# Turning the row maxima in a latent-attention kernel: an fp32r product with eight weight columns, placed ahead of P.V, for an fp32 transpose behind it

## The chip, the cores and the metric

The kernel runs on one core of a Trainium2 chip. The metric is the device time of one execution in microseconds. The core has a matrix engine (TensorE, PE in the rows; its weight loads are PEld), a vector engine (VectorE, DVE), a scalar engine (ScalarE, ACT), GpSimd (POOL) and the SyncE queue (SP), which issues most DMAs. Each runs its own instructions in order and they meet through semaphores.

## The reference, cut to what matters

Six layers in a row work on 2048 tokens of 512 features: three dense ones (the effective weight of the first and third is W plus a sum of low-rank updates, the second has a block mask), a gated feed-forward layer, a latent attention with 128 heads, and the feed-forward layer again. Each has a layer norm in front and a residual around it. The change lies in the attention alone:

```python
c_q, c_kv = x @ Wq_down, x @ Wkv_down                     # 64 latent values each
q_c, k_c, v_c = c_q @ Wq_up, c_kv @ Wk_up, c_kv @ Wv_up   # 4 values a head
q_r, k_r = x @ Wq_rope, x @ Wk_rope                       # 64 a head; 64 for all heads
scores = (q_c . k_c + q_r . k_r) / sqrt(68)
out = softmax(scores) @ v_c                               # 8 sequences of 256 tokens
out = out.reshape(b, s, 512) @ Wo
```

## The kernel before, in words

Values of 32 bits are split into a high part (fp32r, a rounded form of fp32) and a low part, the rest, and a product is made of three fp32r products: high.high, low.high and high.low. `split_products` (lines 54 to 56) issues them; so the lines L54, L55 and L56 of the profile are those of every split product.

The attention stage takes units. A unit is a pair of heads and a group of 512 tokens, two sequences of 256. There are 64 pairs and 4 groups, so 256 units. The stage is a software pipeline of steps: in step k, unit k has its rope queries made, unit k-1 its maxima found, unit k-2 its maxima turned and negated, unit k-3 its scores made, units k-3 and k-4 their exponentials, and in every second step (k even) the two units k-5 and k-6 together are multiplied with the values (P.V). Eight steps make a turn (`TURN`), which is the body of a loop; two turns ahead of the loop and two behind it are written out. A step is described for each engine by a function (`pe_step`, `act_step`, `dve_step`, `pool_step`, `sync_step`); the order of the lines in it is the order of that engine's queue, and nothing else orders the work but the semaphores. `active(i, k, lag)` says whether unit k - lag exists, and `wait_unit` waits for that unit's share of a semaphore.

`pe_step`, for TensorE, has in this order: two groups of products for the maxima of unit k-1 (`maxima(0)`, `maxima(1)`, line L1246; two products of 256 columns each, with 72 rows and 128 columns of weights); the first half of the queries, six products of 512 columns; in even steps P.V (L1281), 32 products with 32 columns of weights and 256 columns streamed, whose outputs go to four strips of 32 partitions in turn; the turning of the maxima (L1290); the other two groups of maxima products; the second half of the queries; and the scores (L1308 and L1309), eight products of 512 columns.

The maxima: VectorE reduces each 128x512 block of score estimates to two values a partition (L1359), so a unit has eight values in each of 128 partitions, the tile `MXS`. TensorE turns this 128x8 tile to 8x128 by a transpose against the identity, into `TR`. `TR` is a corner of the PSUM tile `ST[0]` that later takes the scores, so the transpose waits for the first exponential of unit k-4 to have read it, and the scores wait for the negation to have read `TR`. VectorE negates `TR` and adds a constant (L1378, `NM`), and a DMA writes the result as a row into the query tile, so that the scores come out shifted. VectorE's order in a step is: reductions 0 and 1, in even steps the copy of P.V's sum (L1374), the negation, reductions 2 and 3, and the low parts of the queries.

GpSimd makes the low part of the exponentials (L1178), on which P.V waits (`p_low`), and splits the values and the rope weights. Ahead of the stage, `project_pool` splits the first rope weights, sets rows of `K1` to one (L737, semaphore `ones`) and clears the value tiles.

Of the kernel before, what the change touches and what calls it, by code (L numbers as in the profile page):

```python
# [58 lines left out]
def build(nc, x, wT, mwT, maskT, a_er, b_er, coef, scal, bias, ffw, wdown, wqu, wku, wvu, wrope, wo, out):  # L59
    ctx = ExitStack()  # L60
    with ctx:
# [3 lines left out]
        def sbuf(stack, name, shape, dt):  # L65
            return stack.enter_context(nc.sbuf_tensor(name, shape, dt))
# [65 lines left out]
        X1 = sbuf(set_b, "X1", [P, G, 2, GW], F32R)  # L132
        OSB = sbuf(set_b, "OSB", [P, 2, S], F32)
        VR = sbuf(set_b, "VR", [P, 2 * GT, 2, HD], F32)
        MXS = sbuf(set_b, "MXS", [P, 2, 8], F32)
        NM = sbuf(set_b, "NM", [8, 2, P], F32R)
        sbuf(set_b, "b_gap", [P, 176], F32)
        XAH = sbuf(set_b, "XAH", [P, DC, TOK], F32R)
        XAL = sbuf(set_b, "XAL", [P, DC, TOK], F32R)
        K1 = sbuf(set_b, "K1", [P, TOK], F32R)  # L140
# [581 lines left out]
        def project_pool(pool):  # L722
            pool.wait_ge(sp1["w_loaded"], 16 * 7)
            nc.gpsimd.tensor_scalar(b_wdh[:, :, :], b_wd[:, :].rearrange("p (c n) -> p c n", c=DC), 1.0, 1.0, ALU.mult,
                                    ALU.mult).then_inc(sp1["wd_high"], 1)
            for n in range(3):
                nc.gpsimd.tensor_scalar(b_uph[n], b_up[n], 1.0, 1.0, ALU.mult, ALU.mult).then_inc(sp1["up_high"], 1)
            for g in range(1, G):
                inverse_root(pool, sb, g)
                for n in range(GT * g, GT * (g + 1)):  # L730
                    pool.wait_ge(sb["stats"], g + 1)
                    pool.wait_ge(sb["transposed"], n - 1)
                    nc.gpsimd.tensor_scalar(b_xn[:, n % 2, :], X[:, n, :], rstd[:, n % GT:n % GT + 1],
                                            nbias[:, n % GT:n % GT + 1], ALU.mult, ALU.add).then_inc(sb["normed"], 1)
            split_rope(pool, 0, 0, 0, 0)
            pool.wait_ge(m["wr_low"], 1)
            nc.gpsimd.memset(K1[ROPE:96, :].bitcast(F32), 1.0).then_inc(m["ones"], 1)  # L737
            pool.wait_ge(m["ones"], 1)
            nc.gpsimd.memset(VST[:, :, :, :], 0.0).then_inc(m["vst_init"], 1)
            pool.wait_ge(m["vst_init"], 1)  # L740
            nc.gpsimd.memset(values(0, NT)[:, :, :, :, NV], 1.0).then_inc(m["vst_init"], 1)
# [321 lines left out]
        def active(i, k, lag):  # L1063

            return not isinstance(i, int) or 0 <= TURN * i + k - lag < UNITS
# [5 lines left out]
        def wait_unit(eng, s, i, k, lag, per, off):  # L1071

            if active(i, k, lag):
                eng.wait_ge(s, count(i, k, lag, per, off))
# [162 lines left out]
        def pe_step(pe, i, k):  # L1237
            tg, w = k % G, k // G

            def maxima(j):  # L1240
                h, b = j // 2, j % 2
                if j >= 2 or not (isinstance(i, int) and i * TURN + k - 1 == 0):
                    pe.wait_ge(m["maxed"], count(i, k, 1, 4, j - 1))
                t1 = (k - 1) % G
                for q in range(2):
                    last = nc.tensor.matmul(MX[j % 2][:, S * q:S * (q + 1)],  # L1246
                                            X1[0:HI_ROWS, t1, h, S * b + P * q:S * b + P * (q + 1)],
                                            K1[0:HI_ROWS, GW * t1 + S * b:GW * t1 + S * (b + 1)], start=True,
                                            stop=True)
                last.then_inc(m["mx_ps"], 1)  # L1250

            def queries(cs):
                for c in cs:
                    a = P * c
                    last = split_products(nc, QR, WRH[:, w, a:a + P], WRL[:, w, a:a + P],
                                          XAH[:, c, GW * tg:GW * (tg + 1)], XAL[:, c, GW * tg:GW * (tg + 1)], c == 0,
                                          c == DC - 1)
                return last

            if active(i, k, 1):  # L1260
                wait_unit(pe, m["q_high"], i, k, 1, 1, 1)
                wait_dma(pe, ex_in, i, k, 1, 96)
                maxima(0)
                maxima(1)
            if active(i, k, 0):
                if tg == 0:
                    pe.wait_ge(m["wr_low"], i * 2 + (w + 1))
                wait_unit(pe, m["q_low"], i, k, 1, 1, 1)
                queries((0, 1))
            if active(i, k, 5) and k % 2 == 0:  # L1270
                wait_unit(pe, m["p_low"], i, k, 5, 2, 2)
                pe.wait_ge(m["vst"], pairs_of(i, k - 5) * 4)
                if active(i, k, 7):
                    pe.wait_ge(m["pv_out"], pairs_of(i, k - 7))
                for kt in range(2):
                    for half_p in (PH, PL):
                        for h in range(2):
                            for j in range(4):
                                u, b = k - 6 + j // 2, j % 2
                                at = 1024 * b + 512 * kt + S * h  # L1280
                                last = nc.tensor.matmul(PVO[32 * j:32 * (j + 1), :],  # L1281
                                                        value_tile(u % G * GT + 2 * b + kt, h),
                                                        half_p[:, u % G, at:at + S],
                                                        start=(kt == 0 and half_p is PH and h == 0),
                                                        stop=(kt == 1 and half_p is PL and h == 1))
                last.then_inc(m["pv"], 1)
            if active(i, k, 2):
                wait_unit(pe, m["maxed"], i, k, 2, 4, 4)
                wait_unit(pe, m["exps"], i, k, 4, 2, 1)
                nc.tensor.transpose(TR, MXS[:, k % 2, :], ident[:, :]).then_inc(m["max_t"], 1)  # L1290
            if active(i, k, 1):
                maxima(2)
                maxima(3)
            if active(i, k, 0):
                queries((2, 3)).then_inc(m["q_ps"], 1)
            if active(i, k, 3):
                t3 = (k - 3) % G
                wait_dma(pe, row_in, i, k, 3, 16)
                wait_dma(pe, x2_in, i, k, 3, 16)
                wait_unit(pe, m["q_low"], i, k, 3, 1, 1)  # L1300
                wait_unit(pe, m["neg_max"], i, k, 2, 1, 1)
                for b in range(2):
                    wait_unit(pe, m["exps"], i, k, 4, 2, b + 1)
                    qs = slice(S * b, S * (b + 1))
                    for kt in range(2):
                        both = ST[b][:, 512 * kt:512 * (kt + 1)]
                        ks = slice(GW * t3 + S * b + P * kt, GW * t3 + S * b + P * (kt + 1))
                        nc.tensor.matmul(both, K1[0:KROW + 1, ks], X1[0:KROW + 1, t3, :, qs], start=True, stop=False)  # L1308
                        last = nc.tensor.matmul(both, K2[:, ks], X2[:, t3, :, qs], start=False, stop=True)  # L1309
                    last.then_inc(m["scores"], 1)  # L1310
            if tail(i, k, 3):
                pe.wait_ge(o["wo_in"], 64)
                pe.wait_ge(ot_in[0], 32)
                pe.wait_ge(m["maxed"], 4 * UNITS)
                pe.wait_ge(m["q_low"], UNITS)
                out_early(pe, 0, range(GT - 1))
            if tail(i, k, 4):
                pe.wait_ge(ot_in[1], 32)
                pe.wait_ge(m["exps"], 2 * UNITS)
                out_early(pe, 1, range(GT))  # L1320
                pe.wait_ge(m["pv_out"], UNITS // 2)
                out_early(pe, 0, range(GT - 1, GT))
                pe.wait_ge(ot_in[2], 32)
                out_early(pe, 2, range(GT))
# [170 lines left out]
        with nc.Block() as block:  # L1495
            @block.sync
            def _(sp):
                sp.dma_start(WRAW[:, 0, :], wrope[0]).then_inc(m["wraw_loaded"], 16)
                project_sync(sp)
                sp.wait_ge(m["ones"], 1)  # L1500
                steps(sp, sync_step)
                out_sync(sp)

# [21 lines left out]
            @block.tensor  # L1525
            def _(pe):
                project_pe(pe)

                pe.wait_ge(sp1["v_out"], NT)
                pe.wait_ge(sp1["ex_low"], NEX * G)  # L1530
                pe.wait_ge(sp1["k_low"], G)
                steps(pe, pe_step)
                out_pe(pe)

# [54 lines left out]
```

## Time and profile before

| | us |
|---|---|
| median of three runs | 2701.34 (2698.63 to 2703.73) |
| the profiled execution | 2700.9 |
| its span | 2699.1 |
| TensorE busy | 2630.6, 97% |
| GpSimd busy | 1659.1, 61% |
| ScalarE busy | 1602.9, 59% |
| VectorE busy | 1573.4, 58% |
| mean granted TensorE clock | 0.989 of full speed |

The span runs from the first to the last instruction. Busy time is the time in which at least one instruction of that engine is under way; matmuls overlap each other, so a busy TensorE is not one at its peak, and the time that a matmul takes of the queue is the distance from its start to the next one's. The attention stage lies between about 637 and 2277 us of the span.

### The profile page before, as it was taken

The page shows a single profiled execution, that of the slowest core. Times are in us where ns is not written, and L with a number is a line of the kernel's source. Part 1 is how long each engine was busy: PE and PEld are TensorE (multiplying, and loading weights), DVE is VectorE, ACT ScalarE, POOL GpSimd, SP SyncE. Part 2 cuts the span into 40 slices and gives each one's busy share as a digit, 9 for nine tenths or more (in the row PEclk, how much of TensorE's full clock was granted, in tenths as well). Part 3 has the DMA queues.
Part 4 walks back from the last instruction along what each step waited for, and adds up shares of the span by engine and source line. Part 5 has one row for each costly group of instructions (what it writes and reads, how often), then busy time and mean ns, then how long its engine had stood idle before and what let it go on. Part 6 is the DMA issues. An engine that isn't in the chain of part 4 may idle for free.

```text
span 2699.1 us, 54280 instructions
## 1 busy us (share of the span) xinstructions
PE 2630.6 (97%) x16052; PEld 2138.5 (79%) x16052; DVE 1573.4 (58%) x2761; ACT 1602.9 (59%) x1972; POOL 1659.1 (61%) x1464
## 2 busy tenths in 40 slices
PE   7999999987999999999999999999999998899999
PEld 5878888866888888888888888888888886788887
DVE  6772222256677777777777777777777773322222
ACT  2331222145888888888888888888888885121221
POOL 2442000022899999999999999999999996710000
PEclk9999999998999999999999999999999999999999
DMA  3112000025333333333333333333333436510000
GB/s 136 52 54 78 16 16 0 16 100 203 82 95 95 94 93 96 99 87 96 102 87 94 100 88 98 96 89 98 99 87 96 100 91 211 176 34 0 16 16 16
DMA packets 121095, 222.82 MB, mean 83 GB/s; under 512 B 23633, under 2 KB 50257, under 8 KB 120658
## 3 DMA queue, kind: packets, MB, share of 16 engines
q1 hardware_dynamic: 120514, 221.61, 29.7%
q8 instruction: 31, 0.51, 0.1%
q10 hardware_dynamic: 528, 0.52, 0.1%
q14 instruction: 22, 0.18, 0.0%
HBM read 101.45 MB, written 52.43 MB: 57 GB/s over the span
## 4 chain that ended last, share of the span: by engine, by line
PE 75%; ACT 1%; DMA 1%; DVE 1%; POOL 1%; issue 0%; SPq 0%; ACTq 0%; POOLq 0%; DVEq 0%
PE psum L54 14%; PE psum L55 14%; PE psum L56 14%; PE psum L1246 9%; PE psum L1309 9%; PE psum L1308 9%; PE psum L1281 5%; PE psum L1290 1%; PE psum L932 0%; POOL PL L1178 0%; PE psum L362 0%; DMA att_n<-b_xn 0%; DMA XAL<-att_n 0%; ACT XN L354 0%; DMA b_xn<-att 0%
## 5 line engine op out<-in xcount | busy, mean ns | idle before, releaser
L1178 POOL TENSOR_TENSOR PL<-PB,PH 128x1024 f16<-128x1024 f32 x512 | 1088.9, 2147 | 81.9 <-ACT PH L1337 81.9
L1359 DVE TENSOR_REDUCE MXS<-psum 128x2 f32<-128x512 f32 x1024 | 657.2, 682 | 37.7 <-PE psum L1246 11.5
L1337 ACT CAST PH<-PB 128x1024 f16<-128x1024 f32 x512 | 535.9, 1047 | 44.0
L1333 ACT ACTIVATE PB<-psum 128x1024 f32<-128x1024 f32 x512 | 523.0, 1021 | 15.4 <-PE psum L1309 7.5
L54 PE MATMUL psum<-XAH,WRH 128*128 128x512 f32 x1024 | 412.3, 403 | 0.9 <-ACT VA L893 0.7
L1309 PE MATMUL psum<-X,K 128*128 128x512 f32 x1024 | 407.9, 398 | 0.0
L1308 PE MATMUL psum<-X,K 89*128 89x512 f32 x1024 | 406.3, 397 | 0.6 <-DVE NM L1378 0.6
L55 PE MATMUL psum<-XAH,WRL 128*128 128x512 f32 x1024 | 403.5, 394 | 0.0
L56 PE MATMUL psum<-XAL,WRH 128*128 128x512 f32 x1024 | 402.3, 393 | 0.0
L1246 PE MATMUL psum<-K,X 72*128 72x256 f32 x2048 | 350.2, 293 | 11.8 <-DMA X<-exq 5.7
L497 ACT ACTIVATE SG<-psum 128x512 f32<-128x512 f32 x88 | 52.6, 598 | 513.8 <-PE psum L56 513.8
L347 POOL TENSOR_TENSOR rstd<-veps,minus_half 128x4 f32<-128x4 f32 x24 | 26.0, 1082 | 526.5 <-DVE veps L334 524.7
L517 DVE TENSOR_TENSOR HF<-psum,SG 128x512 f32<-128x512 f32 x88 | 60.9, 692 | 482.6 <-ACT SG L497 482.6
L1246 PEld LDWEIGHTS psum<-K,X 72*128 72x128 f32 x2048 | 297.5, 191 | 55.1 <-issue 10.3
L1387 DVE TENSOR_TENSOR X<-psum,X 64x512 fp32r<-64x512 f32 x256 | 174.8, 683 | 198.2 <-ACT X L1346 198.2
L1346 ACT CAST X<-psum 64x512 fp32r<-64x512 f32 x256 | 148.5, 580 | 236.2 <-PE psum L56 236.2
L54 PE MATMUL psum<-XTH,WH 128*128 128x512 f32 x704 | 274.7, 390 | 3.2 <-DVE XTL L384 3.2
L56 PE MATMUL psum<-XTL,WH 128*128 128x512 f32 x704 | 274.6, 390 | 0.0
L55 PE MATMUL psum<-XTH,WL 128*128 128x512 f32 x704 | 274.5, 390 | 0.0
L1308 PEld LDWEIGHTS psum<-X,K 89*128 89x128 f32 x1024 | 195.5, 191 | 45.2 <-issue 1.2
L1309 PEld LDWEIGHTS psum<-X,K 128*128 128x128 f32 x1024 | 194.9, 190 | 45.3
L56 PEld LDWEIGHTS psum<-XAL,WRH 128*128 128x128 f32 x1024 | 193.0, 188 | 44.6
(150 smaller groups left out, 4142.8 us busy)
## 6 DMA issues: line engine op xcount, KB each, us to landing
X<-X SPq DMA_DIRECT2D x256, 256.0 KB, 3.4
RAW<-in_ffw SPq DMA_DIRECT2D x44, 384.0 KB, 3.1
WRAW<-in_wrope SPq DMA_DIRECT2D x64, 256.0 KB, 3.3
att<-OSB SPq DMA_DIRECT2D x128, 128.0 KB
b_xn<-att SPq DMA_DIRECT2D x32, 512.0 KB, 5.0
exq<-ex_far SPq DMA_DIRECT2D x16, 512.0 KB, 4.4
exk<-ex_near SPq DMA_DIRECT2D x16, 512.0 KB, 4.8
K<-exk SPq DMA_DIRECT2D x256, 32.0 KB
```

Of the source, the lines that this page charges most:

```text
L54: nc.tensor.matmul(out, hi_w, hi_x, start=first, stop=False)
L55: nc.tensor.matmul(out, lo_w, hi_x, start=False, stop=False)
L56: return nc.tensor.matmul(out, hi_w, lo_x, start=False, stop=last)
L1178: nc.gpsimd.tensor_tensor(PL[:, k % G, half_at], PB[:, b, :], PH[:, k % G, half_at], ALU.subtract).then_inc(m["p_low"], 1)
L1246: last = nc.tensor.matmul(MX[j % 2][:, S * q:S * (q + 1)], X1[0:HI_ROWS, t1, h, S * b + P * q:S * b + P * (q + 1)], K1[0:HI_ROWS, GW * t1 ...
L1308: nc.tensor.matmul(both, K1[0:KROW + 1, ks], X1[0:KROW + 1, t3, :, qs], start=True, stop=False)
L1309: last = nc.tensor.matmul(both, K2[:, ks], X2[:, t3, :, qs], start=False, stop=True)
L1333: nc.scalar.activation(PB[:, b, :], ST[b], ACT.Exp, scale=SC).then_inc(m["exps"], 1)
L1337: nc.scalar.copy(PH[:, slot, 1024 * b:1024 * (b + 1)], PB[:, b, :]).then_inc(m["p_high"], 1)
L1346: nc.scalar.copy(X1[0:ROPE, tg, 0, :], QR[0:ROPE, :]).then_inc(m["q_high1"], 1)
L1359: nc.vector.tensor_reduce(MXS[:, (k - 1) % 2, 2 * j:2 * j + 2], MX[j % 2].rearrange("p (q n) -> p q n", q=2), AXX, ALU.max).then_inc(m["ma ...
L1387: nc.vector.tensor_tensor(X2[0:ROPE, tg, 0, :], QR[0:ROPE, :], X1[0:ROPE, tg, 0, :], ALU.subtract)
```

## The change

`MXS` becomes an fp32r tile, so that VectorE's reductions write rounded maxima. A second identity matrix `IDR` in fp32r is made on GpSimd ahead of the stage from the fp32 one; SyncE and TensorE wait for it at the head of the stage, on the semaphore `ones`. The turning of the maxima is now a plain matmul with `MXS` as weights (128 rows, 8 columns) and `IDR` streamed (128 columns), and it stands directly behind the first half of the queries, in front of P.V, with the same two waits. In odd steps, which have no P.V, its place in the queue is the same as before.

```diff
-        MXS = sbuf(set_b, "MXS", [P, 2, 8], F32)
+        MXS = sbuf(set_b, "MXS", [P, 2, 8], F32R)
         NM = sbuf(set_b, "NM", [8, 2, P], F32R)
-        sbuf(set_b, "b_gap", [P, 176], F32)
+        IDR = sbuf(set_b, "IDR", [P, P], F32R)
+        sbuf(set_b, "b_gap", [P, 48], F32)
...
             pool.wait_ge(m["wr_low"], 1)
+            nc.gpsimd.tensor_scalar(IDR[:, :], ident[:, :], 1.0, 1.0, ALU.mult, ALU.mult).then_inc(m["ones"], 1)
+            pool.wait_ge(m["ones"], 1)
             nc.gpsimd.memset(K1[ROPE:96, :].bitcast(F32), 1.0).then_inc(m["ones"], 1)
-            pool.wait_ge(m["ones"], 1)
+            pool.wait_ge(m["ones"], 2)
...
                 queries((0, 1))
+            if active(i, k, 2):
+                wait_unit(pe, m["maxed"], i, k, 2, 4, 4)
+                wait_unit(pe, m["exps"], i, k, 4, 2, 1)
+                nc.tensor.matmul(TR, MXS[:, k % 2, :], IDR[:, :], start=True, stop=True).then_inc(m["max_t"], 1)
             if active(i, k, 5) and k % 2 == 0:
...
                 last.then_inc(m["pv"], 1)
-            if active(i, k, 2):
-                wait_unit(pe, m["maxed"], i, k, 2, 4, 4)
-                wait_unit(pe, m["exps"], i, k, 4, 2, 1)
-                nc.tensor.transpose(TR, MXS[:, k % 2, :], ident[:, :]).then_inc(m["max_t"], 1)
...
-                sp.wait_ge(m["ones"], 1)
+                sp.wait_ge(m["ones"], 2)
...
                 pe.wait_ge(sp1["k_low"], G)
+                pe.wait_ge(m["ones"], 2)
```

## Rows read from the trace of the kernel before

**Rows 1.** The page's head: busy time, share of the span, instructions.
```profile
span 2699.1 us, 54280 instructions
PE 2630.6 (97%) x16052; PEld 2138.5 (79%) x16052; DVE 1573.4 (58%) x2761; ACT 1602.9 (59%) x1972; POOL 1659.1 (61%) x1464
```

**Rows 2.** Windows, mid-stage: us, busy (instructions) by engine, granted clock, DMA share, GB/s.
```profile
700.00:2200.00 1500.00, 1500.00 (x10744) 1219.63 (x10743) 1088.33 (x1910) 1245.13 (x1436) 1371.47 (x1223) 1.00 0.37 95
```

**Rows 3.** The page's chain that ended last, by engine.
```profile
PE 75%; ACT 1%; DMA 1%; DVE 1%; POOL 1%; issue 0%; SPq 0%; ACTq 0%; POOLq 0%; DVEq 0%
```

**Rows 4.** Instructions of L1290 (transpose) and L1281 (P.V): ns min/median/max; idle before.
```profile
L1290 PEld LDWEIGHTS psum<-ident,MXS x256: 83/84/124, 656.6 to 2260.1; 128*8 128x8 f32 x128
L1290 PE MATMUL psum<-ident,MXS x256: 269/271/415, 657.0 to 2260.1; 128*8 128x128 f32 x128
...
  issue: 27.5, 127
...
L1281 PE MATMUL psum<-PH,VST x2048: 272/273/421, 682.2 to 2276.8; 128*32 128x256 f16 x187
```

**Rows 5.** Timeline of PE, step without P.V: start us, us, instruction.
```profile
1404.37 0.40 PE L56 MATMUL psum<-XAL,WRH 128*128 128x512 f32 x1
1404.60 0.27 PE L1290 MATMUL psum<-ident,MXS 128*8 128x128 f32 x1
1404.63 0.72 PE L1246 MATMUL psum<-K,X 72*128 72x256 f32 x4
1405.19 0.40 PE L54 MATMUL psum<-XAH,WRH 128*128 128x512 f32 x1
```

**Rows 6.** The same timeline, the maxima products at the step's head.
```profile
1402.73 0.64 PE L1246 MATMUL psum<-K,X 72*128 72x256 f32 x4
1403.20 0.41 PE L54 MATMUL psum<-XAH,WRH 128*128 128x512 f32 x1
```

**Rows 7.** The same timeline, the next step, which has P.V.
```profile
1410.09 0.39 PE L56 MATMUL psum<-XAL,WRH 128*128 128x512 f32 x1
1410.41 0.40 PE L1281 MATMUL psum<-PH,VST 128*32 128x256 f16 x8
1410.64 0.39 PE L1281 MATMUL psum<-PL,VST 128*32 128x256 f16 x8
...
1411.08 0.39 PE L1281 MATMUL psum<-PL,VST 128*32 128x256 f16 x8
1411.40 0.27 PE L1290 MATMUL psum<-ident,MXS 128*8 128x128 f32 x1
...
1411.99 0.40 PE L54 MATMUL psum<-XAH,WRH 128*128 128x512 f32 x1
```

**Rows 8.** Timeline of the weight loads, step without P.V.
```profile
1404.60 0.54 PEld L1246 LDWEIGHTS psum<-K,X 72*128 72x128 f32 x4
```

**Rows 9.** Timeline of PE at the stage's end: the last P.V, then output products.
```profile
2276.86 0.39 PE L1281 MATMUL psum<-PL,VST 128*32 128x256 f16 x8
2277.18 0.50 PE L54 MATMUL psum<-XAL,XAH 128*128 128x512 f32 x1
2277.52 0.40 PE L55 MATMUL psum<-XAL,XAH 128*128 128x512 f32 x1
```

**Rows 10.** Timeline of DVE, POOL and ACT ahead of the P.V of rows 7.
```profile
1405.15 1.29 DVE L1359 TENSOR_REDUCE MXS<-psum 128x2 f32<-128x512 f32 x2
...
1405.62 4.26 POOL L1178 TENSOR_TENSOR PL<-PB,PH 128x1024 f16<-128x1024 f32 x2
...
1407.99 1.03 ACT L1333 ACTIVATE PB<-psum 128x1024 f32<-128x1024 f32 x1
```

**Rows 11.** Timeline of DVE behind that P.V.
```profile
1411.61 0.42 DVE L1374 COPY OSB<-psum 128x256 f32<-128x256 f32 x1 [1.43 <-PE psum L1281]
1411.95 0.27 DVE L1378 TENSOR_SCALAR NM<-psum 8x128 fp32r<-8x128 f32 x1
1412.15 1.27 DVE L1359 TENSOR_REDUCE MXS<-psum 128x2 f32<-128x512 f32 x2
```

**Rows 12.** Timeline of POOL at the head of the stage.
```profile
645.07 0.62 POOL L1217 TENSOR_SCALAR WRH<-WRAW 128x512 fp32r<-128x512 f32 x1 [31.81 <-DMA WRAW<-in_wrope]
```

## The prediction

> **What bounds the kernel now.** I read the page from the top. Its busy line gives TensorE 97% of the span and no other engine more than 61% [rows 1]. The stretch 700 to 2200 us, the middle of the attention stage, sharpens that: TensorE is busy for all of 1500.00 us at a full granted clock, GpSimd for 1371, ScalarE for 1245, VectorE for 1088 [rows 2]. The chain of waits is three quarters TensorE, and no other engine has more than 1% of it [rows 3]. So in this stage a nanosecond of TensorE's queue is a nanosecond of the kernel, both ways, unless one of the others becomes the bound; GpSimd, the nearest, has 9% of the time free.
>
> A busy share of 100% hides what an instruction is worth, because matmuls overlap: the transpose lasts 0.27 us [rows 4] but doesn't cost that. What counts is the distance from start to start. I take it from the timeline of TensorE, for the two kinds of step that alternate.
>
> Steps without P.V [rows 5]: the last product of the first half of the queries starts at 1404.37, the transpose at 1404.60 (0.23 later, the ordinary pace of 512 columns, so nothing is lost ahead of it), and the next query product at 1405.19. Between are the transpose and four maxima products, 0.59 us. Four maxima products with nothing in front take 1402.73 to 1403.20, 0.47 [rows 6]. The transpose costs 0.12 us. (The record of the first product behind it starts after only 0.03 us but is a long one; the distances on either side are what I trust.)
>
> Steps with P.V [rows 7]: query product 1410.09, first P.V product 1410.41: 0.32 instead of 0.23, a switch that costs 0.09. The groups of eight P.V products follow at 0.22 to 0.23; these are 256 columns each, and eight in 0.22 us can only be if four run side by side, each in its own 32 columns of the array. From the last group (1411.08) to the transpose (1411.40) it is 0.32 instead of 0.22: the switch back costs 0.10. Then 0.59 again to the next query product (1411.99), so the transpose costs 0.12 here too.
>
> There are 256 transposes; 127 of them have an "issue" gap before their weights, together 27.5 us, 0.22 each [rows 4]. These are the ones behind P.V; 129 stand behind queries.
>
> **The change part by part.**
>
> *What one pass saves.* The transpose lasts 271 ns, as a P.V product of 256 columns does (273) [rows 4], though it streams 128: it takes two columns' time for each. Products of 256 columns follow each other at 0.47 / 4 = 0.12 us [rows 6], so one pass over 128 columns should stream in 0.06, and two in 0.12, which is what it costs now. The saving looks like 0.06 us a step. It isn't one, because of what is behind it: a maxima product with 128 columns of weights, whose load starts only at 1404.60, when the transpose starts [rows 8]. What such a load costs uncovered is seen at 2277.18: a product of 128 weight columns directly behind P.V takes 0.34 us to the next instead of 0.23 [rows 9], so 0.11 of load shows. A transpose of 0.06 would leave 0.05 of that load bare, and the sum stays at 0.11 to 0.12. Bounds for a step without P.V, if nothing else changes: 0.06 gained to nothing. I take nothing.
>
> *What dropping the transpose mode does.* The new product has 8 columns of weights and writes 8 rows; the only other products here so narrow are those of P.V, with 32, and they make the array switch. The transpose with its 8 columns doesn't. Either narrowness makes the switch and the transpose is exempt from it, or the type does (P.V is in 16 bits, everything else in 32). What speaks for narrowness: P.V runs in quarters of the array (its outputs lie 32 partitions apart in the code), so the array is in another setting there, while the 72 weight rows of the maxima switch nothing [rows 5]. I take narrowness, so the new product is run like a P.V product.
>
> The Trainium skill, TensorEngine Tiling, section Tiling Modes, says that changing the tiling mode, not the tile, drains TensorE; the 0.09 and 0.10 agree. Its section on incompatible features says that column tiling excludes the transpose mode for fp32; that the transpose shows no switch agrees too. By these two rules the new product pays the switches, which is the case I forecast.
>
> *Steps without P.V, 129 of them.* Into the narrow setting 0.09, own stream 0.06, out of it 0.10, and then the load of the maxima weights, which can't start before the switch is over, 0.11 bare: 0.36. Less the 0.12 of today: +0.24. 129 x 0.24 = 31 us. Bounds: 0.06 gained (above) and 0.28 lost (its own load of 8 columns bare as well, 8/128 of 0.11, and the rounding of four distances read to 0.01).
>
> *Steps with P.V, 127.* In front, the switch in is paid already; the product joins P.V's setting and adds its stream, 0.06. Behind, the transpose's 0.12 goes, but the maxima weights are then loaded directly behind P.V, which costs 0.11 bare [rows 9]: 0.01 gained. Together +0.05, 127 x 0.05 = 6 us. Bounds: 0.01 gained (the product is wholly covered by the switch), and 0.15 lost (a change of type inside the setting drains once more, 0.10).
>
> *Its waits, moved past P.V.* The product waits for the four maxima of unit k-2 and for the first exponential of unit k-4. In the step shown it would start about 1410.4; the last of the two reductions that it needs ended at 1405.15 + 1.29 = 1406.44, the exponential at 1407.99 + 1.03 = 1409.02 [rows 10]. Margins 4.0 and 1.4 us, so nothing queued behind it (P.V, then maxima, queries, scores) is held up. P.V itself waits for GpSimd, whose work ends at 1405.62 + 4.26 = 1409.88 [rows 10]; 0.5 us of margin, and a later P.V adds to it. If that cover were gone, P.V would slip by the shortfall in each pair of steps.
>
> *What the earlier product gives its readers.* Nothing. On VectorE the copy of P.V's sum (1411.61) stands in front of the negation that reads the product (1411.95) and waits for P.V's end, and the reductions follow it at once (1412.15) [rows 11]. This order isn't touched. The row's DMA is issued behind the negation, for a unit whose scores come a step later. So this leg moves with P.V.
>
> *The rest.* VectorE writes the maxima as fp32r from the same instruction. GpSimd makes one more copy, 128x128, before the stage; the next thing it does there comes after 31.8 us of idleness [rows 12]. The added waits on it at the stage's head are long satisfied. Nothing.
>
> *Sum.* The profiled execution took 2700.9 us, with a span of 2699.1. 2700.9 + 31 + 6 = 2738 us, +1.4%. The median of the runs, 2701.3, is 0.4 away; the same figure stands for it.
>
> **The rivals.**
>
> 1. *The type makes the switch, not the width.* The new product is then an fp32r product like its neighbours. Without P.V: 0, since the load behind it sets the pace. With P.V: it stands outside P.V's setting, its 0.06 come on top, and 0.01 is gained behind: +0.05 to +0.07. 127 x 0.06 = 8: 2709 us. For it: an 8-column instruction without a switch is in the trace 129 times. Against: that one is a transpose, and eight P.V products in 0.22 us are a matter of width.
>
> 2. *Faster: one pass counts.* The load of the maxima weights goes under the tail of the product ahead of it, so the 0.06 is saved in each of 129 steps (8 us), and in front of P.V the product disappears in the switch (127 x 0.01 = 1 us): 2692 us. It decides if the load behind a short product costs less than 0.11. Against it: the load's record starts exactly where the transpose does [rows 8], and the 0.34 behind P.V [rows 9].
>
> 3. *Not one pass.* The trace has no fp32r product under 256 columns. Were one of 128 to take four passes, it would stream in 0.22 to 0.23 instead of 0.06, 0.16 more. With the switches: 256 x 0.16 = 41 on top, 2779 us. Without them: 129 x (0.22 - 0.12) + 127 x (0.22 - 0.01) = 40, 2741 us, and this would look like my forecast in time but not in the timeline. Nothing in the profile speaks for it beyond the missing row.
>
> 4. *It all cancels*: the product is covered by P.V's switch, as in 2, and the load sets the pace elsewhere. 127 x 0.01 gained: 2700 us.
>
> **How the numbers follow.** Forecast 0.54, rival 1 0.21, rival 2 0.10, rival 3 0.09, rival 4 0.06. The likeliest is 2738. Its own range, from half the bare load seen (129 x 0.19) to its bounds for a slower switch (129 x 0.28 + 127 x 0.08), is 2731 to 2747. The range has to reach rival 1 on the left and leaves out rivals 2 and 4 and the upper case of 3, 2 in 10 together: 2706 to 2748. A measurement of this kernel can tell about 0.2%, 5.4 us. Faster by more: rival 2 and a little of 4, 0.11. Within: the rest of 4 and the low end of rival 1 (127 x 0.04 and under), 0.10. Slower: 0.79.
>
> **What would show it.** On TensorE's timeline in a step without P.V: from the last query product to the new product 0.32 rather than 0.23, and from the new product to the next query product about 0.74 to 0.80 rather than 0.59; weights of the maxima with an "issue" gap in front in all 256 steps, not in 127. In a step with P.V: query product to new product 0.32, new product to the first P.V product 0.06, last P.V group to the next query product 0.90 as now (1411.08 to 1411.99). If the query product stands 0.23 ahead of the new one, and P.V shows the gap, rival 1 holds. If the distance from it to the query product behind falls below 0.59, rival 2 does. If the record of the new product is longer than 0.27 us, it isn't one pass. I would be wrong altogether if VectorE's negation started to wait for something else, or if TensorE came to wait for another engine in the middle.

## The result and the profile after

The changed kernel takes 2706.74 us (median of 20 runs, 2703.51 to 2712.19) against 2701.70 for the kernel before (20 runs): a ratio of 1.0020, 95% interval 1.0014 to 1.0027. It is slower by 5.0 us. The forecast was slower by 37, to 2738; what came is within 3 us of rival 1, 2709.

The page of the changed kernel, its head and its chain by engine, and behind them the middle of the stage by windows:

```profile
span 2703.9 us, 54281 instructions
PE 2636.6 (98%) x16052; PEld 2147.9 (79%) x16052; DVE 1579.3 (58%) x2761; ACT 1603.0 (59%) x1972; POOL 1659.1 (61%) x1465
...
PE 75%; ACT 1%; DMA 1%; DVE 1%; POOL 1%; issue 0%; SPq 0%; ACTq 0%; POOLq 0%; DVEq 0%
```
```profile
700.00:2200.00 1500.00, 1500.00 (x10718) 1224.13 (x10717) 1088.20 (x1903) 1240.25 (x1430) 1365.44 (x1218) 1.00 0.38 94
```

These answer [rows 1 to 3]. TensorE is still busy for all 1500 us of the middle at full clock, and gets through 10718 products there instead of 10744: nobody waits, the queue itself has become longer. The turning product and its weight load, over the whole kernel (ns min/median/max), answer [rows 4]:

```profile
L1276 PEld LDWEIGHTS psum<-IDR,MXS x256: 85/88/130, 653.9 to 2262.2; 128*8 128x8 f32 x128
L1276 PE MATMUL psum<-IDR,MXS x256: 219/222/308, 654.1 to 2262.2; 128*8 128x128 f32 x128
...
  issue: 0.7, 1
```

The product lasts 222 ns instead of 271: it is one pass (*e7* below puts two behind each other, 0.06 us apart). And the "issue" gaps ahead of its weights, 127 of them with 27.5 us before, are down to one; they now stand ahead of the weights of the maxima products, 35.9 us in 132 places. Now TensorE's timeline, first a step without P.V (against [rows 5]), then one with P.V (against [rows 7]):

```profile
1405.21 0.39 PE L56 MATMUL psum<-XAL,WRH 128*128 128x512 f32 x1
1405.44 0.22 PE L1276 MATMUL psum<-IDR,MXS 128*8 128x128 f32 x1
1405.50 0.69 PE L1249 MATMUL psum<-K,X 72*128 72x256 f32 x4
1406.02 0.40 PE L54 MATMUL psum<-XAH,WRH 128*128 128x512 f32 x1
```
```profile
1398.37 0.40 PE L56 MATMUL psum<-XAL,WRH 128*128 128x512 f32 x1
1398.60 0.22 PE L1276 MATMUL psum<-IDR,MXS 128*8 128x128 f32 x1
1398.76 0.40 PE L1288 MATMUL psum<-PH,VST 128*32 128x256 f16 x8
...
1399.42 0.39 PE L1288 MATMUL psum<-PL,VST 128*32 128x256 f16 x8
1399.74 0.74 PE L1249 MATMUL psum<-K,X 72*128 72x256 f32 x4
1400.32 0.40 PE L54 MATMUL psum<-XAH,WRH 128*128 128x512 f32 x1
```

Without P.V there is no switch: 0.23 to the new product, and from the query product ahead of it to the one behind the maxima 0.81 us, against 0.82 before. Half of the streaming time is gone, and only 0.01 us of that shows. With P.V the same distance is 1.95 against 1.90. P.V starts 0.16 behind the new product, so the switch lies there, behind the product's own 0.06, where before it lay behind a query product (0.32 - 0.23 = 0.09). At the other end, last P.V group to next query product is 0.90, against 0.91. So +0.05 in 127 steps and -0.01 in 129: 127 x 0.05 - 129 x 0.01 = 5.1 us, the whole of the 5.0. The medians over all such steps of the stage say the same: 1.946 against 1.899 us with P.V and 0.811 against 0.820 without, which makes 4.8.

The load behind the product, on the timeline of the weight loads (against [rows 8]):

```profile
1405.21 0.09 PEld L1276 LDWEIGHTS psum<-IDR,MXS 128*8 128x8 f32 x1
1405.44 0.54 PEld L1249 LDWEIGHTS psum<-K,X 72*128 72x128 f32 x4
```

As before it starts with the turning product (1405.44) and not earlier, so a product that is shorter than this load uncovers it.

### The profile page after: what moved, and what is told of

The parts are those of the page before. It is cut to its first block, busy times and chain, and to the rows that moved or that the text cites. A ratio compares the mean times of both kernels' runs of the same rounds, so it can differ in the third digit from the quotient of the medians.

```text
span 2703.9 us, 54281 instructions
## 1 busy us (share of the span) xinstructions
PE 2636.6 (98%) x16052; PEld 2147.9 (79%) x16052; DVE 1579.3 (58%) x2761; ACT 1603.0 (59%) x1972; POOL 1659.1 (61%) x1465
## 4 chain that ended last, share of the span: by engine, by line
PE 75%; ACT 1%; DMA 1%; DVE 1%; POOL 1%; issue 0%; SPq 0%; ACTq 0%; POOLq 0%; DVEq 0%
PE psum L54 14%; PE psum L55 14%; PE psum L56 13%; PE psum L1249 10%; PE psum L1312 9%; PE psum L1311 9%; PE psum L1288 5%; PE psum L1276 1%; PE psum L935 1%; POOL PL L1181 0%; PE psum L363 0%; DMA att_n<-b_xn 0%; DMA b_xn<-att 0%; DMA XAL<-att_n 0%; ACT XN L355 0%
## 5 line engine op out<-in xcount | busy, mean ns | idle before, releaser
L1362 DVE TENSOR_REDUCE MXS<-psum 128x2 fp32r<-128x512 f32 x1024 | 657.1, 682 | 38.4 <-PE psum L1249 11.5
L1336 ACT ACTIVATE PB<-psum 128x1024 f32<-128x1024 f32 x512 | 523.0, 1022 | 13.6 <-PE psum L1312 5.8
L1249 PEld LDWEIGHTS psum<-K,X 72*128 72x128 f32 x2048 | 295.5, 190 | 79.2 <-issue 35.9
```

The source lines that it names most:

```text
L1249: last = nc.tensor.matmul(MX[j % 2][:, S * q:S * (q + 1)], X1[0:HI_ROWS, t1, h, S * b + P * q:S * b + P * (q + 1)], K1[0:HI_ROWS, GW * t1 ...
L1336: nc.scalar.activation(PB[:, b, :], ST[b], ACT.Exp, scale=SC).then_inc(m["exps"], 1)
L1362: nc.vector.tensor_reduce(MXS[:, (k - 1) % 2, 2 * j:2 * j + 2], MX[j % 2].rearrange("p (q n) -> p q n", q=2), AXX, ALU.max).then_inc(m["ma ...
```

## Experiments

Each kernel was timed beside the kernel before on the same chip; differences are against that run's own median of before.

**Form and place apart.** *e1* takes the new product, but leaves it behind P.V; *e2* takes the new place for the old transpose.

```diff
 # e1: from the changed kernel; the block is moved behind P.V
                 last.then_inc(m["pv"], 1)
+                nc.tensor.matmul(TR, MXS[:, k % 2, :], IDR[:, :], start=True, stop=True).then_inc(m["max_t"], 1)
 # e2: from the kernel before; the block is moved ahead of P.V
+                nc.tensor.transpose(TR, MXS[:, k % 2, :], ident[:, :]).then_inc(m["max_t"], 1)
             if active(i, k, 5) and k % 2 == 0:
```

> The fp32r product in the transpose's old place, behind P.V. If the loss is the place (the product stands outside P.V's setting, so its 0.06 us are added ahead of the switch, while behind P.V the maxima weights are loaded bare in any case): steps without P.V as in the changed kernel (0.00 to 0.01 gained of 0.12), steps with P.V as before; 2699 to 2702 us, the same as before. If the loss is the form (the fp32r product itself costs more): like the changed kernel, 2706 to 2707 us.

> The fp32 transpose in the new place, in front of P.V. Place theory: the transpose streams 0.11 us instead of the product's 0.06 ahead of the switch, so a step with P.V costs 0.10 more than before, 127 x 0.10 = 13: 2714 us. If the form were to blame and the place free: 2701 us.

e1: 2702.86 against 2700.26, a ratio of 1.0004, interval 0.9995 to 1.0013: no difference that can be told from none. In its step with P.V the stretch from query product to query product is 1.90 (1397.19 to 1399.09), as before. e2: 2712.29, +12.0 us (1.0044, 1.0030 to 1.0057), where 13 were expected. Behind P.V the form neither gains nor costs anything that shows; the place costs, and costs more the longer the thing put there streams. e2's step with P.V, on TensorE's timeline:

```profile
1401.61 0.39 PE L56 MATMUL psum<-XAL,WRH 128*128 128x512 f32 x1
1401.84 0.27 PE L1273 MATMUL psum<-ident,MXS 128*8 128x128 f32 x1
1402.04 0.40 PE L1285 MATMUL psum<-PH,VST 128*32 128x256 f16 x8
...
1402.71 0.39 PE L1285 MATMUL psum<-PL,VST 128*32 128x256 f16 x8
1403.03 0.74 PE L1246 MATMUL psum<-K,X 72*128 72x256 f32 x4
1403.60 0.40 PE L54 MATMUL psum<-XAH,WRH 128*128 128x512 f32 x1
```

P.V starts 0.20 behind the transpose, 0.04 more than behind the product, most of what the second half of its stream takes, and the step's stretch is 1.99 against 1.90: 127 x 0.09 = 11.

**What makes the array switch: type or width.** *e3* makes P.V wide (three quarters of its products are left out, so the output is another one), *e4* makes the turning product 16 bits, *e5* makes it 16 bits and wide (it no longer turns the maxima).

```diff
 # e3: from the changed kernel
-                            for j in range(4):
-                                u, b = k - 6 + j // 2, j % 2
+                            for j in range(1):
+                                u, b = k - 6, 0
...
-                                last = nc.tensor.matmul(PVO[32 * j:32 * (j + 1), :],
-                                                        value_tile(u % G * GT + 2 * b + kt, h),
+                                last = nc.tensor.matmul(PVO[0:96, :],
+                                                        VST[:, u % G * GT + 2 * b + kt, :, :].rearrange("p h c -> p (h c)"),
 # e4: from the changed kernel
+        MXS = sbuf(set_b, "MXS", [P, 2, 8], BF16)
+        IDR = sbuf(set_b, "IDR", [P, P], BF16)
 # e5: from e4
+                nc.tensor.matmul(ST[0][:, 0:P], IDR[:, :], IDR[:, :], start=True, stop=True).then_inc(m["max_t"], 1)
```

> The changed kernel, with P.V made of 8 products of 96 weight columns (bf16 weights, fp16 streamed) instead of 32 of 32 columns; most of P.V's work is left out, and the unused weight columns hold ones instead of zeros, so the output is another one. Theory A (the 16-bit type makes the switch): P.V still starts 0.15 us behind the turning product, and 0.20 us lie between its last product and the maxima. Theory B (running in quarters of the array makes it): no gap; P.V's first product 0.06 to 0.07 us behind the turning product, the maxima 0.11 to 0.12 behind P.V's last, and the weights have no issue gap.

> The changed kernel with maxima and identity in bf16 (the maxima are rounded to 8 bits of mantissa). Under A and B alike the turning product now takes P.V's setting: this is the case that was forecast. Steps without P.V: query product to turning product 0.32 instead of 0.23, from there to the next query product 0.8 instead of 0.57; steps with P.V: 0.32, then P.V 0.06 behind it. 129 x 0.24 + 127 x 0.05 = 37 over the kernel before: 2738 us. If a 16-bit product of 8 columns switches nothing: 2706 us.

> As the run with a bf16 turning product, but its weights are the 128 columns of the bf16 identity and its output 128 rows, so the maxima are not turned (their place is overwritten with the identity). Type theory: the switches stay, 0.32 from query product to turning product in the steps without P.V, and about 2738 us. Width theory (16-bit products of at most 32 columns run in quarters, this one doesn't): 0.23, and the turning product to the next query product 0.57 as in the changed kernel; about 2706 us, P.V steps 3.14 us as there.

e3 took 2674.43 us in its one run, 26 less than the kernel before and so 31 less than the changed kernel, though P.V streams the same eight times 256 columns. Its step with P.V:

```profile
1410.24 0.40 PE L56 MATMUL psum<-XAL,WRH 128*128 128x512 f32 x1
1410.48 0.22 PE L1276 MATMUL psum<-IDR,MXS 128*8 128x128 f32 x1
1410.54 0.38 PE L1288 MATMUL psum<-PH,VST 128*96 128x256 f16 x2
...
1411.19 0.38 PE L1288 MATMUL psum<-PL,VST 128*96 128x256 f16 x2
1411.33 0.72 PE L1249 MATMUL psum<-K,X 72*128 72x256 f32 x4
1411.89 0.40 PE L54 MATMUL psum<-XAH,WRH 128*128 128x512 f32 x1
```

P.V is as much bf16 and fp16 as ever, but it starts 0.06 behind the turning product and the maxima 0.14 behind its last pair of products: no switch on either side, and 1.65 us for the stretch instead of 1.95. The type alone doesn't make it. (127 x 0.30 would be 38; why the time fell by only 31 was not looked into.)

e4 took 2733.44, +33.2 us (1.0119, 1.0103 to 1.0134). A step of each kind:

```profile
1407.66 0.39 PE L56 MATMUL psum<-XAL,WRH 128*128 128x512 f32 x1
1407.98 0.22 PE L1276 MATMUL psum<-IDR,MXS 128*8 128x128 bf16 x1
1408.13 0.74 PE L1249 MATMUL psum<-K,X 72*128 72x256 f32 x4
1408.70 0.40 PE L54 MATMUL psum<-XAH,WRH 128*128 128x512 f32 x1
```
```profile
1400.85 0.39 PE L56 MATMUL psum<-XAL,WRH 128*128 128x512 f32 x1
1401.16 0.22 PE L1276 MATMUL psum<-IDR,MXS 128*8 128x128 bf16 x1
1401.17 0.43 PE L1288 MATMUL psum<-PH,VST 128*32 128x256 f16 x8
...
1402.76 0.40 PE L54 MATMUL psum<-XAH,WRH 128*128 128x512 f32 x1
```

Without P.V this is nearly the step that was forecast for the changed kernel: 0.32 to the product, 0.15 out of it, 0.72 to the next query product (0.74 to 0.80 forecast), 1.04 for the stretch instead of 0.82. The price of 0.24 was right to 0.02; it is this product that pays it, and not the fp32r one. With P.V it isn't: P.V starts 0.01 behind the product and not 0.06, and the stretch is 1.91 in this step against 1.90 before, with a median of 1.93 over the stage. In P.V's setting the product costs 0.01 to 0.03 more than the transpose behind P.V did.

e5 took 2705.93 in its one run, and its step without P.V has no switch:

```profile
1406.10 0.39 PE L56 MATMUL psum<-XAL,WRH 128*128 128x512 f32 x1
1406.33 0.23 PE L1276 MATMUL psum<-IDR 128*128 128x128 bf16 x1
...
1406.93 0.40 PE L54 MATMUL psum<-XAH,WRH 128*128 128x512 f32 x1
```

The cases together:

| product | bits | weight columns | switches |
|---|---|---|---|
| P.V | 16 | 32 | yes |
| e4, turning | 16 | 8 | yes |
| e3, P.V | 16 | 96 | no |
| e5, turning | 16 | 128 | no |
| changed kernel, turning | 32 (fp32r) | 8 | no |
| kernel before, transpose | 32 (fp32) | 8 | no |

It takes both, 16 bits and few columns. Neither theory of the prediction had that. Where between 32 and 96 columns the change lies, whether it is the weights or the streamed side that has to be in 16 bits, and what a 32-bit product of 9 to 127 columns does, no run shows.

**Own stream or load behind it.** *e6* leaves the turning out (the row is a constant, the signal comes from the last query product of the first half); *e7* issues the new product twice.

```diff
 # e6: from the kernel before
-                queries((0, 1))
+                last = queries((0,))
...
+                last = queries((1,))
+                if active(i, k, 2):
+                    last.then_inc(m["max_t"], 1)
...
+                nc.vector.tensor_scalar(NM[:, k % 2, :], TR, 0.0, 0.0, ALU.mult, ALU.add).then_inc(m["neg_max"], 1)
 # e7: from the changed kernel
+                nc.tensor.matmul(TR, MXS[:, k % 2, :], IDR[:, :], start=True, stop=True)
                 nc.tensor.matmul(TR, MXS[:, k % 2, :], IDR[:, :], start=True, stop=True).then_inc(m["max_t"], 1)
```

> The kernel before without turning: its signal is given by the last query product of the first half, and the row is a constant. Place theory: steps without P.V shorter by what the transpose costs beside the load behind it, 0.11 to 0.12; steps with P.V by 0.01 only, since the maxima weights behind P.V are then loaded bare. 129 x 0.115 + 127 x 0.01 = 16: 2684 us. If the transpose's cost were its own stream in both places: 256 x 0.11 = 28, 2672 us.

> The changed kernel with each turning product issued twice. The second is followed by the same load as the first was, so each step shows the product's own stream: 0.06 more in steps without P.V and with it, 256 x 0.06 = 15 over the changed kernel: 2721 us. If a short product costs 0.11 whatever stands behind it: 256 x 0.11 = 28, 2734 us. If it is four passes: 256 x 0.22 = 56, 2762 us.

e6: 2683.84 against 2701.31, 17.5 us less (0.9937, 0.9921 to 0.9954). Without P.V the stretch from query product to query product is 0.71 instead of 0.82; with P.V it is 1.88 against 1.90 (medians over the stage 1.886 and 1.899), since the maxima weights are now bare:

```profile
1402.43 0.40 PE L56 MATMUL psum<-XAL,WRH 128*128 128x512 f32 x1
1402.75 0.40 PE L1287 MATMUL psum<-PH,VST 128*32 128x256 f16 x8
...
1403.42 0.39 PE L1287 MATMUL psum<-PL,VST 128*32 128x256 f16 x8
1403.74 0.73 PE L1246 MATMUL psum<-K,X 72*128 72x256 f32 x4
1404.31 0.40 PE L54 MATMUL psum<-XAH,WRH 128*128 128x512 f32 x1
```

129 x 0.11 + 127 x 0.02 = 17. So the transpose that the change took away from behind P.V had cost 0.01 to 0.02 there, not the 0.11 that it cost elsewhere.

e7: 2721.49, +20.2 over before and 15 over the changed kernel; 256 x 0.06 = 15. Its step without P.V has the two products at

```profile
1398.05 0.22 PE L1276 MATMUL psum<-IDR,MXS 128*8 128x128 f32 x1
1398.11 0.22 PE L1277 MATMUL psum<-IDR,MXS 128*8 128x128 f32 x1
```

0.06 apart. One pass streams in 0.06. So a lone product of this kind costs 0.10 without P.V (0.81 against e6's 0.71), and a second one only 0.06 more: the part above the stream is paid once, by the product that has the long load behind it.

**A version that follows from this.** A turning is nearly free directly behind P.V and costs 0.11 to 0.12 in the other steps. So *e8* turns the maxima of two units at once, in the steps with P.V, behind P.V.

```diff
 # e8: from the kernel before
+        MXS = sbuf(set_b, "MXS", [P, 2, 16], F32)
+        NM = sbuf(set_b, "NM", [16, 2, P], F32R)
+        PVO, TR = AUX[:, 0:S], AUX[0:16, S:S + P]
...
 # pe_step: maxima(0), maxima(1), queries((0, 1)), maxima(2), maxima(3), queries((2,)), P.V, then
+            if active(i, k, 1) and k % 2 == 0:
+                wait_unit(pe, m["maxed"], i, k, 1, 4, 4)
+                nc.tensor.transpose(TR, MXS[:, (k - 2) // 2 % 2, :], ident[:, :]).then_inc(m["max_t"], 1)
+            if active(i, k, 0):
+                queries((3,)).then_inc(m["q_ps"], 1)
...
 # sync_step: one wait and two rows in the even steps
+            if active(i, k, 1) and k % 2 == 0:
+                sp.wait_ge(m["neg_max"], pairs_of(i, k - 2))
+                for a in range(2):
+                    sp.dma_start(X1[KROW:KROW + 1, (k - 2 + a) % G, :, :].bitcast(F32),
```

> Built on the kernel before, with its fp32 transpose: the maxima of two units are turned at once, 128x16 to 16x128, in the steps with P.V alone, directly behind P.V, where the place theory says that a turning costs 0.01 us because the weights of the next product are loaded bare in any case. The steps without P.V have none. So that all eight maxima groups are there in time, the second two groups and a third of the second half of the queries are moved in front of P.V, TR lies in the free half of P.V's bank, and the two rows are sent together. Place theory: 128 times the 0.11 to 0.12 of a transpose in a step without P.V, 14 to 15 us less: 2686 to 2688 us. If a transpose costs its own 0.11 wherever it stands, the same count of half as many would also save 14 us, so it is the P.V steps that tell: 3.10 + 3.74 us as before under the place theory. Rival for the time: the negation, now one for two units and behind P.V's copy, or the row's DMA comes late for the next step's scores and TensorE waits 0.5 us or more in each pair of steps, 64 us lost.

2771.92, +70 us (1.0258). The rival came true, in another place than it named. The list of waits has a line that the kernel before has once with 5.7 us, and TensorE's timeline shows one of them:

```profile
PE psum L1247 <- DMA X<-exq: 62.0, 30, 5.8
```
```profile
1426.20 0.74 PE L1247 MATMUL psum<-K,X 72*128 72x256 f32 x4 [1.98 <-DMA X<-exq]
```

What SyncE issued ahead of it:

```profile
1417.48 0.67 SPq L1142 DMA_DIRECT2D X<-NM  x1
1418.60 0.66 SPq L1021 DMA_DIRECT2D b_xn<-att  x1
...
1422.53 0.28 SPq L1137 DMA_DIRECT2D X<-exq  x1
```

The queue waits for the negation, which is now late in the step; in one step of eight the large load of the settled sums stands behind that wait, and the small rows that the next maxima need come behind both.

The waits are not the whole loss: 62.0 us instead of 5.7, less the 14 that were to be saved, make 42 of the 70. About 23 more go with TensorE's clock, an estimate from the mean granted clock of the two profiled executions, 0.981 over 2773.5 us against 0.989 over 2699.1. Behind the wait of 2.14 us that ended at 795.37 us, for one, the granted clock is 0.50 from 797.0 to 800.4, the lower of the two levels (1.2 GHz instead of 2.4), while in the kernel before it is full from 700 to 2200 us. So a queue that stops for 2 us can lose more than the 2 us. That leaves about 5 us, which nothing here explains.

*e9* moves the second row one step on and both transfers of the sums ahead of the wait:

```diff
 # e9: from e8, sync_step
+            if k == 4 and from_turn(i, 2):
+                store_settled(sp, i)
+            if k == 6 and from_turn(i, 1):
+                load_terms(sp, i)
+            if active(i, k, 2):
+                a = k % 2
+                if a == 0:
+                    sp.wait_ge(m["neg_max"], pairs_of(i, k - 2))
+                sp.dma_start(X1[KROW:KROW + 1, (k - 2) % G, :, :].bitcast(F32),
```

> The run with pairs turned behind P.V, with SyncE's queue put right: the second row of a pair is sent one step later, behind that step's loads, and the two transfers of the settled sums (load_terms, store_settled) stand in front of the wait for the negation instead of behind it. In that run TensorE stood still once in each turn of eight steps, 2.0 us, for loads of the queries' small rows (X<-exq) that this queue issued late, about 62 us in all. If that was all, it goes, and the 0.11 to 0.12 saved in each second step shows: 2701 - 14 = 2687 us. If it doesn't go, 2740 us or more.

2687.33 against 2698.55: 11.2 us less than before, ratio 0.9955, interval 0.9941 to 0.9969, faster than both kernels. The wait is back to what it was, one time,

```profile
PE psum L1248 <- DMA X<-exq: 5.8, 1, 5.8
```

and two steps together take 12.40 us (maxima at 1396.09 and at 1408.49) where they took 12.52 (maxima at 1402.73 [rows 6] and at 1415.25):

```profile
1396.09 0.64 PE L1248 MATMUL psum<-K,X 72*128 72x256 f32 x4
...
1405.80 0.28 PE L1300 MATMUL psum<-ident,MXS 128*16 128x128 f32 x1
...
1408.49 0.64 PE L1248 MATMUL psum<-K,X 72*128 72x256 f32 x4
```
```profile
1415.25 0.64 PE L1246 MATMUL psum<-K,X 72*128 72x256 f32 x4
```

The last line is of the kernel before. The medians over the stage are 12.45 and 12.57.

128 x 0.12 would be 15; the spans of the two profiled executions, 2685.5 and 2699.1, are 13.6 apart, and the timed ratio allows 8 to 16. Which of e9's two moves did it was not tried.

## Why the prediction was wrong

- *What bounds the kernel*: right. The differences measured here are sums of start-to-start distances on TensorE, except e8's, which is waits and clock, and a part of e3's.
- *What one pass saves*: right. 0.06 of stream (e7), and nearly all of it paid back ahead of the product behind; 0.01 was left where nothing was forecast, 1 us in all. That it is the load which sets this pace is argued from where the load starts and from e7; no run made the load shorter.
- *What dropping the transpose mode does*: this is the step that failed. It argued from two rows, P.V narrow and switching, the transpose narrow and not, to "narrowness, and the transpose is exempt". That left out that the two also differ in bits, as a condition beside the width and not instead of it. In the changed kernel the new product starts 0.23 behind the query product, not the 0.32 of a switch, and the maxima 0.06 behind it. Of the two explanations offered each was half: the changed kernel shows that 8 columns in fp32r don't switch, e3 and e5 that 16 bits alone don't. No run speaks against the two rules of the Trainium skill (TensorEngine Tiling, section Tiling Modes on the drain at a change of mode, section Feature Incompatibilities on the transpose in fp32); that a plain narrow product is therefore tiled was my addition, and wrong for fp32r.
- *Steps without P.V*, +0.24 forecast, -0.01 measured. As a price for a narrow 16-bit product it held in e4 (+0.22). The 31 us of the forecast are this term alone, and with the 1 us gained instead they are all of the distance from 2738 to 2707.
- *Steps with P.V*, +0.05 forecast and +0.05 measured, but by luck, for it came by rival 1's road: the product stands outside P.V's setting and its stream comes on top. In P.V's setting (e4) the exchange costs 0.01 to 0.03, not the 0.05 that I wrote, since P.V's first products start 0.01 behind it and don't wait for its stream.
- *Behind P.V*: 0.01 gained forecast, 0.01 measured, 0.02 in e6. This reading of one row at the stage's end [rows 9] decided the sign, and held.
- *Waits, readers, setup*: right. VectorE's negation follows the copy at once as before, and nothing new waits.
- *Rival 1* came true in its numbers, 2709 against 2707, though its reason (the type) was not the whole one. The chance of 0.21 for it was too low for a choice between two readings that no row could decide: a plain narrow product in 32 bits or a wide one in 16 would have decided it, and the trace of the kernel before has neither.
- *The range*, 2706 to 2748, does hold the 2706.74, at its very edge, and only because it was stretched to reach rival 1. The forecast mechanism had its own, 2731 to 2747, and missed it. By the prediction's mark of 5.4 us the result even counts as no change; the interval over 20 runs of each kernel tells it from none.

## What to carry to other kernels

Price an instruction in a full TensorE queue by the distance between its neighbours with and without it, not by its length: a product about as short as what the weight load behind it costs bare (0.11 here) gives back almost nothing when it is made shorter (0.01 of 0.06). Look for the places where that load is bare anyway, such as behind a switch of the array's setting: a short product costs 0.01 to 0.02 there, and 0.05 to 0.09 more in front of the switch. And when a wait is moved later in a DMA queue, list what stands behind it in every step of the turn, also in the one that comes once in eight.

## What the runs showed of the hardware

- A switch of the array into column quarters and back costs 0.09 and 0.10 us and bares 0.11 of the load behind it; P.V in 96 columns took 0.30 less per step for the same streamed columns (e3).
- Whether a product made the array switch went with 16 bits and few weight columns together (the table above): 8 and 32 columns in 16 bits did, 96 and 128 in 16 bits did not, 8 in fp32r did not.
- An fp32r product of 128 streamed columns is one pass, 0.06 us from start to start (e7); the fp32 transpose of the same size takes two columns' time for each, 0.04 more of it visible in front of P.V (e2).
- Behind waits in TensorE's queue the granted clock fell from full to 0.50 (e8: a wait of 2.14 us ended at 795.37 us, and the clock was 0.50 from 797.0 to 800.4 us).
